# One unmasked q projection feeding V and z, the z split on GpSimd, and GpSimd passes in pieces

### Which function is being tuned?

```python
def cond(x, mask, Wq, Wo):                       # B=8, D=128, T=256, NH=8, dk=16
    q = transpose(x, (0, 2, 1)) @ Wq.T
    qh = q.reshape(B, T, NH, dk).transpose(0, 2, 1, 3)
    scores = scale * einsum('bhqd,bhkd->bhqk', qh, qh)
    logits = (scores * cmask + (1.0 - cmask) * NEG) * rmask
    ctx = einsum('bhqk,bhkd->bhqd', softmax(logits), qh)
    return transpose(ctx.transpose(0, 2, 1, 3).reshape(B, T, D) @ Wo.T, (0, 2, 1))

def ffn(x, w_gate, w_up, w_down, g):             # H=256, I=1024
    activated = bit_linear(x, w_up) * square(relu(bit_linear(x, w_gate)))
    return bit_linear(subln(activated, g), w_down)
# bit_linear: x to 8 bits by its row's largest magnitude, w to -1, 0, 1 by the mean of |w|
# result: x + ffn(cond(x, mask, Wq, Wo), ...)
```

### Which lines change?

- `wq` now comes with its columns permuted from the host, so its copy `wq_dh` is gone. One float32 projection of unmasked x for each batch goes to `QP`; ScalarE copies it to `qt`; TensorE turns it with two transposes to `VP`; ScalarE copies it to `v_sb`, now with 4 buffers. The masked projection, the separate V projection and the two subtracting matmuls are gone.
- GpSimd makes z = q * mask and its three bf16 parts in five passes of 128x256 (`split_z`). ScalarE no longer reads out parts.
- At the start GpSimd fills the stacks' rows of ones before anything that waits for a load; the mask's rows come after the split of batch 0. The masking of x is gone; the splits stand between the ternary passes.
- The ternary passes go in 4 pieces of 512 columns each, and `gain_act` in two halves, each after its half of the activation.

The diff, without the declarations of semaphores:

```diff
@@ -22,7 +22,9 @@
 OFFSET = 2.0 ** 14
 SLOTS = 6
 STORES = 3
+VBUFS = 4
 CUBE_STEPS, TOK_STEPS = 3, 5
+PIECES = 4
 DMA = 16
 
 
@@ -57,12 +59,10 @@
 
         ident = sb("ident", [P, P])
         ident_b = sb("ident_b", [P, P], BF16)
-        minus_ident = sb("minus_ident", [P, P], BF16)
         ones = sb("ones", [P, P])
         x_all = sb("x_all", [P, B, T])
-        xm = sb("xm", [P, B, T])
+        mask_all = sb("mask_all", [P, B, T])
         wq = sb("wq", [P, D])
-        wq_dh = sb("wq_dh", [P, DK, HEADS])
         wo = sb("wo", [P, D])
         gain = sb("gain", [P, I])
         mask_bt = sb("mask_bt", [B, T])
@@ -78,7 +78,10 @@
         consts = sb("consts", [P, 2])
 
         zt = [sb(f"zt{p}", [P, 3, T], BF16) for p in range(2)]
-        v_sb = [sb(f"v_sb{p}", [P, TT, HEADS, VW]) for p in range(2)]
+        qt = [sb(f"qt{p}", [P, T]) for p in range(2)]
+        z_sb = sb("z_sb", [P, T])
+        z_rest = sb("z_rest", [P, T])
+        v_sb = [sb(f"v_sb{n}", [P, TT, HEADS, VW]) for n in range(VBUFS)]
 
         stack = [sb(f"stack{p}", [P, 2, 2, HH, T], BF16) for p in range(2)]
         neg_max = sb("neg_max", [P, HEADS, TT])
@@ -108,13 +111,13 @@
         LG = [psum[:, 2, :], psum[:, 3, :]]
         PV = psum[:, 4, :]
         CQ = psum[:, 5, :]
-        ZP = psum[:, 6, 0:T]
+        QP = psum[:, 6, 0:T]
         VP = psum[:, 6, T:2 * T]
         MT = psum[0:2 * HH, 7, 0:T // 2].bitcast(BF16)
         CT = psum[:, 7, T:2 * T]
         WS = psum[:, 5, 0:3]
         turned = CQ.rearrange("p (n w) -> p n w", w=VW)
-        v_cols = [v_sb[p][:, :, :, 0:DK].rearrange("p k h d -> p (k h) d") for p in range(2)]
+        v_cols = [v_sb[n][:, :, :, 0:DK] for n in range(VBUFS)]
 
 
         GT = [psum[:, 0, :], psum[:, 1, :]]
@@ -251,7 +254,7 @@
                              src.rearrange("(k p) n -> p k n", p=P)[:, at, :]).then_inc(w_in[w], DMA)
 
             def load_masks(n, first, last):
-                sp.dma_start(xm[:, first:last, :], mask[first:last].rearrange("(o b) t -> o (b t)", o=1).to_broadcast([P, (last - first) * T])
+                sp.dma_start(mask_all[:, first:last, :], mask[first:last].rearrange("(o b) t -> o (b t)", o=1).to_broadcast([P, (last - first) * T])
                              ).then_inc(mask_in[n], DMA)
 
             sp.dma_start(x_all[:, 0, :], x[0]).then_inc(x_in[0], DMA)
@@ -310,28 +313,18 @@
 
         @block.tensor
         def _(pe):
-            def project(far, b):
-
-                if far is not None:
-                    pe.wait_ge(xm_done, 3 if 2 <= far < 4 else 4 if far >= 4 else far + 1)
-                    if far > 0:
-                        pe.wait_ge(part_done[2], far)
-                elif b is not None:
-                    pe.wait_ge(part_done[2], B)
-                if b is not None and b > 0:
-                    pe.wait_ge(v_done, b)
-                if far is not None:
-                    mm = pe.matmul(ZP, wq_dh[:, :, :].rearrange("p d h -> p (d h)"), xm[:, far, :], start=True, stop=True)
-                if b is not None:
-                    for k in range(TT):
-                        mm = pe.matmul(VP[:, k * D:(k + 1) * D], x_all[:, b, k * P:(k + 1) * P], wq[:, :],
-                                       start=(far is None and k == 0), stop=True, skip_group_check=True)
-                mm.then_inc(proj_done, 1)
-
-            def subtract_part(far, s):
-                pe.wait_ge(part_done[s], far + 1)
-                pe.matmul(ZP, minus_ident[:, :], zt[far % 2][:, s, :], start=False, stop=True,
-                          skip_group_check=True).then_inc(rest_done[s], 1)
+            def project(far):
+
+                pe.wait_ge(x_in[min(far, 2)], DMA)
+                if far > 0:
+                    pe.wait_ge(v_done, far)
+                pe.matmul(QP, wq[:, :], x_all[:, far, :], start=True, stop=True).then_inc(proj_done, 1)
+
+            def turn_q(far):
+                pe.wait_ge(qt_done, far + 1)
+                for k in range(TT):
+                    mm = pe.transpose(VP[:, k * P:(k + 1) * P], qt[far % 2][:, k * P:(k + 1) * P], ident[:, :])
+                mm.then_inc(vt_done, 1)
 
             def scores(b, h):
                 if h % HH == 0:
@@ -365,7 +358,7 @@
                     if g == 0 and b > 0:
                         pe.wait_ge(pv_copied, b)
                 for j in range(HH):
-                    mm = pe.matmul(PV[j * VW:(j + 1) * VW, g * T:(g + 1) * T], v_sb[b % 2][:, k, g * HH + j, :],
+                    mm = pe.matmul(PV[j * VW:(j + 1) * VW, g * T:(g + 1) * T], v_sb[b % VBUFS][:, k, g * HH + j, :],
                                    probs[:, g * HH + j, k, :], start=(k == 0), stop=(k == TT - 1))
                 if k == TT - 1:
                     mm.then_inc(pv_done, 1)
@@ -428,10 +421,10 @@
                             times_v(old, 1, h - 1)
                         if h == 3:
                             turn_pv(old)
-                    if h == 2 and b is not None:
-                        project(far, b)
-                    if h in (4, 6) and far is not None:
-                        subtract_part(far, h // 2 - 2)
+                    if h == 2 and far is not None:
+                        project(far)
+                    if h == 4 and far is not None:
+                        turn_q(far)
                     if h in (5, 6) and prev is not None:
                         times_v(prev, 0, h - 5)
                     if h == 6 and old is not None:
@@ -446,17 +439,14 @@
             pe.wait_ge(ident_done, 1)
             pe.wait_ge(ident_b_done, 1)
             pe.wait_ge(wq_in, DMA)
-            pe.wait_ge(wq_dh_done, 1)
-            pe.wait_ge(minus_ident_done, 1)
             for far in (0, 1):
-                project(far, None)
-                subtract_part(far, 0)
-                subtract_part(far, 1)
+                project(far)
+                turn_q(far)
             pe.wait_ge(ones_done, 1)
             sum_up(0)
             scores(0, 0)
             step(0)
-            pe.wait_ge(v_ones_done, 2)
+            pe.wait_ge(v_ones_done, VBUFS)
             step(1)
             pe.wait_ge(wo_in, DMA)
             for s in range(2, B + 1):
@@ -478,7 +468,7 @@
             def gate_up(b):
                 pe.wait_ge(x_int_t_done, b + 1)
                 if b == 0:
-                    pe.wait_ge(w_ready, 2)
+                    pe.wait_ge(w_ready, 2 * PIECES)
                     pe.wait_ge(max_done, HEADS * B)
                     pe.wait_ge(probs_done, HEADS * B)
                 for c in range(2):
@@ -503,7 +493,7 @@
             def down(b):
                 pe.wait_ge(y_int_t_done, b + 1)
                 if b == 0:
-                    pe.wait_ge(w_ready, 3)
+                    pe.wait_ge(w_ready, 3 * PIECES)
                     pe.wait_ge(ctx_done, B)
                     pe.wait_ge(attn_done, B - 1)
                 else:
@@ -540,20 +530,18 @@
                     act_e.wait_ge(pv_done, 2 * (b - 1) + h // HH + 1)
                 act_e.activation(probs[:, h, :, :].rearrange("p k q -> p (k q)"), LG[h % 2], ACT.Exp, scale=SCALE).then_inc(probs_done, 1)
 
-            def take_v(b):
-                act_e.wait_ge(proj_done, b + 3)
-                if b >= 2:
-                    act_e.wait_ge(pv_done, 2 * (b - 1))
-                act_e.activation(v_cols[b % 2], VP.rearrange("p (n d) -> p n d", d=DK), ACT.Copy).then_inc(v_done, 1)
-
-            def take_part(far, s):
-                if s == 0:
-                    act_e.wait_ge(proj_done, far + 1)
-                    if far >= 2:
-                        act_e.wait_ge(z_stored[far % 2], STORES * DMA * (far // 2))
-                else:
-                    act_e.wait_ge(rest_done[s - 1], far + 1)
-                act_e.activation(zt[far % 2][:, s, :], ZP, ACT.Copy).then_inc(part_done[s], 1)
+            def take_q(far):
+                act_e.wait_ge(proj_done, far + 1)
+                if far >= 2:
+                    act_e.wait_ge(z_done, far - 1)
+                    act_e.wait_ge(vt_done, far - 1)
+                act_e.activation(qt[far % 2][:, :], QP, ACT.Copy).then_inc(qt_done, 1)
+
+            def take_v(far):
+                act_e.wait_ge(vt_done, far + 1)
+                if far >= VBUFS:
+                    act_e.wait_ge(pv_done, 2 * (far - VBUFS + 1))
+                act_e.activation(v_cols[far % VBUFS], VP.rearrange("p (k d h) -> p k h d", k=TT, h=HEADS), ACT.Copy).then_inc(v_done, 1)
 
             def place_max(b, c):
                 act_e.wait_ge(mt_done, 2 * b + c + 1)
@@ -588,10 +576,10 @@
                 for h in range(HEADS):
                     if h == 3 and old is not None:
                         copy_pv(old)
-                    if h == 3 and b is not None:
-                        take_v(b)
-                    if h in (3, 5, 7) and far is not None:
-                        take_part(far, h // 2 - 1)
+                    if h == 3 and far is not None:
+                        take_q(far)
```

(106 more changed lines are left out.)

### What does the profiler show before the change?

The page is one execution under the profiler, slowest core; times in us unless marked ns, Lnnn a source line. Parts: engine busy times, 40 slices in busy tenths (PEclk is TensorE's granted clock), DMA queues, the critical chain, the costliest instruction groups (busy, mean ns, idle before and its releaser), DMA issues.

```text
span 167.8 us, 2843 instructions
## 1 busy us (share of the span) xinstructions
PE 122.0 (73%) x886; PEld 67.4 (40%) x886; DVE 107.5 (64%) x225; ACT 103.2 (62%) x205; POOL 63.1 (38%) x106
## 2 busy tenths in 40 slices
PE   0360976989979699879699999974476658664373
PEld 0130524647436346455354644432152343342241
DVE  0150787666655756636858691339996998997641
ACT  3130043667798358787456878778929877877520
POOL 2873079200000660000950000109875667667800
PEclk9999999999999969999879999999969987999755
DMA  4987773274765614622602201200000000010000
GB/s 131 312 274 216 242 225 92 68 217 148 234 192 172 205 57 133 213 84 95 207 3 95 98 6 23 103 0 2 0 6 31 0 31 31 0 37 31 33 31 31
DMA packets 16223, 17.24 MB, mean 103 GB/s; under 512 B 1344, under 2 KB 12112, under 8 KB 16208
## 3 DMA queue, kind: packets, MB, share of 16 engines
q1 hardware_dynamic: 16208, 17.06, 32.9%
HBM read 12.26 MB, written 4.73 MB: 101 GB/s over the span
## 4 chain that ended last, share of the span: by engine, by line
PE 42%; issue 14%; DMA 13%; DVE 13%; ACT 7%; POOL 6%; SPq 3%; DVEq 0%; ACTq 0%
PE psum L356 8%; PE psum L368 8%; PE psum L343 8%; POOL acts_g L880 6%; PE psum L512 4%; DMA image<-zt 4%; DMA w_raw<-wd_t 3%; PE psum L324 3%; PE psum L327 3%; DMA w_raw<-wu_t 2%; DVE neg_max L666 2%; DVE y_int_t L781 2%; DMA wq<-wq_t 2%; DMA stack<-image 2%; SPq L239 2%
## 5 line engine op out<-in xcount | busy, mean ns | idle before, releaser
L666 DVE TENSOR_REDUCE neg_max<-psum 128x2 f32<-128x512 f32 x64 | 42.7, 687 | 26.5 <-PE psum L343 26.2
L541 ACT ACTIVATE probs<-psum 128x512 f32<-128x512 f32 x64 | 37.4, 595 | 15.6 <-PE psum L356 15.1
L343 PE MATMUL psum<-stack 96*128 96x256 bf16 x128 | 28.0, 311 | 5.0 <-DMA stack<-image 3.9
L356 PE MATMUL psum<-stack 99*128 99x256 bf16 x128 | 26.5, 294 | 3.3 <-ACT probs L541 2.8
L880 POOL TENSOR_TENSOR acts_g<-act,gain 128x1024 f32<-128x1024 f32 x8 | 18.8, 2350 | 12.7 <-issue 5.8
L829 POOL TENSOR_SCALAR w_raw<-w_raw,w_scale 128x2048 f32<-128x2048 f32 x3 | 5.9, 1972 | 43.4 <-DVE w_scale L700 43.4
L368 PE MATMUL psum<-probs,v_sb 128*32 128x256 f32 x256 | 21.1, 406 | 0.0
L490 PE MATMUL psum<-w_int,x_int_t 128*128 128x512 bf16 x64 | 16.7, 407 | 0.9 <-ACT x_int_t L618 0.9
L885 POOL TENSOR_TENSOR tok<-tok 128x1 f32<-128x1 f32 x40 | 8.0, 199 | 24.7 <-DMA gain<-subln 20.9
L343 PEld LDWEIGHTS psum<-stack 96*128 96x128 bf16 x128 | 13.4, 109 | 9.6 <-DMA stack<-image 5.2
L512 PE MATMUL psum<-w_int,y_int_t 128*128 128x256 bf16 x64 | 11.6, 342 | 7.5 <-DVE y_int_t L781 7.5
(11 more groups left out here) (71 smaller groups left out, 182.9 us busy)
## 6 DMA issues: line engine op xcount, KB each, us to landing
stack<-image SPq DMA_DIRECT2D x32, 192.0 KB, 2.9
image<-zt SPq DMA_DIRECT2D x16, 128.0 KB, 2.7
image<-zt SPq DMA_DIRECT2D x8, 192.0 KB, 2.9
w_raw<-wg_t SPq DMA_DIRECT2D x2, 512.0 KB, 5.2
w_raw<-wu_t SPq DMA_DIRECT2D x2, 512.0 KB, 5.3
w_raw<-wd_t SPq DMA_DIRECT2D x2, 512.0 KB, 5.2
out<-out_sb SPq DMA_DIRECT2D x8, 128.0 KB, 1.7
x_all<-x SPq DMA_DIRECT2D x1, 768.0 KB, 7.8
```

The lines of the kernel that those rows point to most:

```text
L343: mm = pe.matmul(SC[h % 2][:, q * T:(q + 1) * T], two[0:KZ, STAT, h % HH, q * P:(q + 1) * P], two[0:KZ, MOV, h % HH, :], start=True, stop= ...
L356: mm = pe.matmul(LG[h % 2][:, k * T:(k + 1) * T], two[0:KL, STAT, h % HH, k * P:(k + 1) * P], two[0:KL, MOV, h % HH, :], start=True, stop= ...
L541: act_e.activation(probs[:, h, :, :].rearrange("p k q -> p (k q)"), LG[h % 2], ACT.Exp, scale=SCALE).then_inc(probs_done, 1)
L666: dve.tensor_reduce(neg_max[:, h, :], SC[h % 2].rearrange("p (q k) -> p q k", q=TT), AX_X, ALU.max, negate=True).then_inc(max_done, 1)
```

### How long did it take before?

| | |
|---|---|
| Time, median of 3 (range) | 171.01 us (169.8 to 171.27) |
| Profiled execution, its own time | 169.57 us |
| Its span | 167.8 us |
| Mean granted TensorE clock | 0.928 |
| TensorE busy | 122.0 us (73%) |
| VectorE busy | 107.5 us (64%) |
| ScalarE busy | 103.2 us (62%) |
| GpSimd busy | 63.1 us (38%) |
| Chain that ended last, by engine | TensorE 42%, issue 14%, DMA 13%, VectorE 13%, ScalarE 7%, GpSimd 6% |

### What was expected?

TensorE's nearly full stream was taken to bound attention, VectorE and ScalarE the feed-forward rounds. TensorE -2.5, ternary pieces -2.5, rounds -4.5, head +1.8 and collisions +0.5 gave -7.2 us: 170.5 to 163 us, range 158.5 to 167.5.

### Did it help?

The edit saved 6.7% of the run time.

The changed kernel takes 161.18 us (median, 159.09 to 163.51) beside 170.96 us for the kernel before: a ratio of 0.933, 95% interval 0.928 to 0.939. Measured once more on another chip it takes 159.48 us beside 169.11: ratio 0.9365, 0.926 to 0.947. Both say 9.6 to 9.8 us less; the prediction said 163 us, 158.5 to 167.5.

What follows compares the result with a forecast made beforehand.

Steps and rivals of the forecast that it cites:

- The limit named for the rounds: Feed-forward rounds: once blocking and the wait for the maximum shrink, ScalarE's 5.3 us a round limits.
- the forecast's average round of 6.2 us: Feed-forward stage: rounds go from 6.2 to about 5.5 us, 4.5 us less over the stage.
- the three terms of the prediction: Attention steps and head: 2.5 us off TensorE's stream, 1.8 us lost in the head, 0.5 us lost to new collisions.
- The feared way to slower: GpSimd's splits block casts and row maxima, adding 1 us a step; acts_g halves block the copy of y; then 173 us.

### Why was the prediction right, and which of its terms were not?

**The main cause of the outcome** is GpSimd's work cut into pieces: ternary passes of 512 columns hold VectorE's short operations for less time, and the subln multiply starts on its first half earlier. The kernel before with only the ternary passes in pieces and the subln multiply in halves took 161.1 us, where the kernel before took 169.1 and the whole change 159.5 us on the same chip. Within that, the ternary pieces look like the larger part: with the passes whole again the changed kernel took 165.4 us, 5.9 us more by the medians of four runs each and 4.7 us by the fastest. Made alone on the kernel before, the pieces (ratio 0.982) and the halves (0.985) cannot be told apart.

**Ternary passes.** The prediction saw that 128x8 casts of VectorE waited for the running GpSimd pass (1.49 us instead of 0.18), counted about 1 us at each of three weights and put 2.5 us on it. The mechanism is right and the size too small: this term came out at 4.7 to 5.9 us when the pieces alone were undone, and at about 3 us (ratio 0.982, interval 0.965 to 0.998) or 5.3 us (medians) when they alone were made. What the term left out is what follows in TensorE. TensorE idled 1.7 us for one held cast, and then its granted clock stood at 0.50, the 1.2 GHz level, for most of the next 6 us. Across one such place the step took 9.58 us with pieces, 10.84 us with the held cast alone, and 13.82 us with the held cast and the low clock, so there the clock cost more than the hold. The trace of before showed it already: granted clock 0.58 and 0.56 in the four microseconds behind the hole at 56 us. Over nine profiles the clock fell behind nine of ten held casts at the second and third weight, and at none of the eight such places with pieces. So the fall does not follow every hole, and it comes at other holes too; that this is why runs of the same kernel lie up to 6% apart is likely and not shown.

The Trainium skill, page "SBUF — State Buffer", section "SBUF: two separate sides", says that VectorE and GpSimd share one pair of ports as an exclusive lock held for a whole instruction. The trace agrees: the held cast ended within 0.05 us of the end of the GpSimd pass, and with passes of 0.6 to 0.7 us no cast or subtraction there took more than 0.64 us. The Trainium skill, page "TensorE: Matmul & The Clock Gate", section "What's actually happening", describes two clock levels chosen by how busy the engine has lately been; the two levels are the 1.00 and 0.50 of these windows.

**Subln multiply.** The prediction gave 4.5 us to the feed-forward rounds, for two reasons at once: x_round no longer held, and the multiply starting before the second activation. It came out at 2.4 us by the time with the halves alone, and at about 3.3 us by the mean length of that stage: 60.0 to 61.2 us in five profiles of kernels with early halves, 63.1 to 64.0 us in four without. The first reason gave nothing by itself. With halves that still waited for the whole activation, x_round took 0.68 us instead of 1.76, VectorE then waited 0.77 us for the end of the multiply, and the kernel took 172.5 us where before took 169.6. The gain needs the earlier start, which ends the multiply about 1.4 us behind VectorE's second activation instead of 2.4 us or more. The limit named for the rounds was about right in size: the ScalarE instructions of one add up to 5.2 us, and the shortest full rounds take 5.37 us in all nine profiles. ScalarE also waits 0.62 us in such a round for VectorE's activation, so that it sets the limit alone is not shown. Two rounds were already that short before, so there was less to win than the forecast's average round of 6.2 us suggested.

**Projection and steps.** The prediction took 4 us off TensorE's stream and counted 2.5 us of them, since the steps also wait for transfers. TensorE's busy time up to the first x_round fell from 75.6 us (everything but the projection) to 71.7 (whole change), about the 4 us foretold, though part of it can be the clock (0.96 and 0.98); both profiles still reach the first x_round at 93.8 us. Of this work little arrived at the end.

**Head.** The first store was forecast at 11.1 us instead of 9.3, behind the five GpSimd passes and the mask's rows; it left at 11.19, and the first scores began at 18.13 us instead of 16.59. This term was right, as a delay at that place. With the projection, the split and the new head alone the kernel took 169.2 us beside 169.6 (ratio 0.994, interval 0.986 to 1.002), where the three terms of the prediction add up to -0.2 us. With everything else in place they were worth 1.6 us, with overlapping ranges, so their exact worth stays open.

**The sum.** The forecast took 7.2 us off and 9.6 to 9.8 us came off. The ternary pieces were counted 0.5 to 3.4 us too small and the halves 1 to 2 us too large; the two errors partly cancel, and that the time fell well inside the range is in part luck. The sum also starts at 170.5 us, where the kernel before took 171.0. The feared way to slower, new splits holding casts in every step and first halves holding the copy of y, did not come: in the changed kernel no cast under a split took more than 0.54 us, and the copy of y took 0.69 us under a running half as it does without one.

**What stays open.** The parts made alone multiply to 0.961, the whole is 0.933 to 0.937. The intervals of the parts reach up to 1.6% each way, and by the medians of all runs the parts multiply to 0.953 and the whole is 0.943. So whether the parts help each other stays open.

### What carries over to other kernels?

Look for short VectorE instructions that take many times their usual length and end with a GpSimd instruction; cut the GpSimd instruction there into pieces, and price the TensorE hole behind it together with the granted clock in the microseconds that follow. When one wait hides another, as the held x_round hid the wait for the multiply's end, count only what shortens the last of them: start the producer on its first half of the data. Read rounds one by one before taking an average, since the shortest can already show the floor.

### What did the runs show of the hardware?

- A hole of about 2 us in TensorE's work went with granted clock 0.50 in some profiles and not in others. At the first held subtraction the clock stayed at 1.00 in the profile of before, with TensorE busy 0.61 us between 24 and 26 us. With the halves alone, whose program is the same up to there, TensorE was idle between 24 and 26 us and the clock was 0.67 there and 0.50 from 26 to 30 us.
- On GpSimd a float32 multiply of two tensors took 2.35 us for 128x1024, 1.27 for 128x512 and 0.72 for 128x256; a pass with one tensor took 1.97 us for 128x2048 and 0.69 for 128x512. Four such pieces add up to 2.76 us against 1.97, and the kernel was faster all the same.
- Not every VectorE instruction is held by GpSimd: in the rounds 128x1 operations took 0.15 to 0.21 us and the copy of y out of PSUM 0.69 us under a running multiply, while x_round (128x256 from SBUF) was held for 1.4 us.
